# Spreading the rounding of the FFN weights over the attention steps, with the context split, merges and bias moved

**Profiler page.** One profiled execution on the slowest core, in us unless ns is written; L12 is line 12 of the kernel. 1 busy time (PEld: TensorE's weight loads), 2 busy tenths in 40 slices (PEclk: granted clock), 3 DMA queues, 4 the chain that ended last, 5 costly groups with the idle time before them and its releaser, 6 DMA issues.

```text
span 159.8 us, 3578 instructions; the slowest of 8 cores (157.9 to 159.8 us)
## 1 busy us (share of the span) xinstructions
PE 149.6 (94%) x1386; PEld 107.6 (67%) x1386; DVE 105.5 (66%) x285; ACT 73.6 (46%) x185; POOL 26.5 (17%) x42
## 2 busy tenths in 40 slices
PE   4999999995999999995999989999999999999993
PEld 1334855463576779764789767979937986588492
DVE  0247733889709959999998586562425795981882
ACT  3021554750944726619328375165022354536561
POOL 3141000606010401445200000000070004010100
PEclk9999999999999999999999999999999999999999
DMA  3999999999600007994000025003220350000001
GB/s 86 205 262 277 181 260 260 212 340 287 274 10 0 0 8 172 267 314 205 5 8 6 0 33 234 0 0 133 63 71 4 131 131 4 4 2 2 4 0 66
DMA packets 5318, 18.06 MB, mean 113 GB/s; under 512 B 1227, under 2 KB 1619, under 8 KB 4214
## 3 DMA queue, kind: packets, MB, share of 16 engines
q1 hardware_dynamic: 5302, 17.83, 40.0%
HBM read 16.45 MB, written 1.32 MB: 111 GB/s over the span
## 4 chain that ended last, share of the span: by engine, by line
PE 43%; DVE 19%; DMA 14%; issue 11%; SPq 7%; ACT 3%; POOL 0%; POOLq 0%; DVEq 0%; ACTq 0%
DMA ctx_raw<-in_ctxT 14%; PE bank L1151 6%; PE bank L1222 5%; PE bank L1230 4%; PE bank L1174 4%; PE bank L1290 3%; DVE pr L781 3%; PE bank L1203 3%; PE bank L1317 2%; PE bank L1130 2%; SPq L275 2%; SPq L278 2%; PE bank L1190 2%; DVE negmax L766 2%; DVE w_amax L806 1%
## 5 line engine op out<-in xcount | busy, mean ns | idle before, releaser
L513 ACT ACTIVATE pT<-bank 128x512 f32<-128x512 f32 x16 | 9.6, 601 | 12.9 <-PE bank L1203 12.9
L507 ACT ACTIVATE pr<-bank,negmax 128x252 f32<-128x252 f32 x32 | 14.7, 472 | 0.0
L781 DVE TENSOR_SCALAR pr<-pr,rinv 128x252 f32<-128x252 f32 x32 | 13.4, 460 | 0.6
L491 ACT ACTIVATE v<-bank 128x512 f32<-128x512 f32 (+1 forms) x16 | 9.6, 598 | 8.1 <-PE bank L1174 4.2
L482 ACT ACTIVATE kT<-bank 128x504 f32<-128x504 f32 x16 | 9.6, 598 | 6.6 <-PE bank L1151 6.6
L788 DVE COPY oT<-bank 128x256 f32<-128x256 f32 x8 | 3.4, 423 | 13.3 <-PE bank L1222 13.3
L1203 PE MATMUL bank<-ident,pr 128*128 128x128 f32 x64 | 10.2, 281 | 2.0 <-DVE pr L782 1.9
L432 POOL TENSOR_TENSOR rstd<-var,minus_half 128x1 f32<-128x1 f32 (+1 forms) x4 | 2.5, 618 | 55.2 <-DVE var L676 41.9
L1203 PEld LDWEIGHTS bank<-ident,pr 128*128 128x128 f32 x64 | 7.1, 140 | 6.2 <-DVE pr L782 2.8
L505 ACT ACTIVATE pr<-shift 128x8 f32<-128x8 f32 x16 | 3.4, 215 | 17.0 <-DVE shift L768 17.0
L416 POOL TENSOR_TENSOR w_q<-w_raw,w_unit 128x1024 bf16<-128x1024 f32 x4 | 7.7, 1920 | 21.2 <-DVE w_raw L834 21.2
(11 more groups left out here) (163 smaller groups left out, 350.5 us busy)
## 6 DMA issues: line engine op xcount, KB each, us to landing
w_ipa<-in_W_ipa SPq DMA_DIRECT2D x2, 768.0 KB, 19.1
ctx_raw<-in_ctxT SPq DMA_DIRECT2D x2, 514.0 KB, 14.1
a_wq<-in_Wq SPq DMA_DIRECT2D x2, 512.0 KB, 15.1
a_wv<-in_Wv SPq DMA_DIRECT2D x2, 512.0 KB, 14.6
a_wo<-in_Wo SPq DMA_DIRECT2D x1, 1024.0 KB, 12.0
w_raw<-in_w_fc SPq DMA_DIRECT2D x1, 1024.0 KB, 8.6
w_raw<-in_w_proj SPq DMA_DIRECT2D x1, 1024.0 KB, 10.7
b_wq<-in_b_Wq SPq DMA_DIRECT2D x1, 1024.0 KB, 8.1
```

Of the source, the lines that this page charges most:

```text
L491: act.activation(v[j // G % 2][0:m, j % G, :], value_bank(j)[0:m, :], ACT.Copy).then_inc(S["v_done"], 1)
L507: m = act.activation(pr[q][:, b, 0:ORG], s_view[q][:, b, 0:ORG], ACT.Exp, bias=negmax[q][:, 0, b:b + 1], accum_out=sums[q][:, 0, b:b + 1])
L781: dve.tensor_scalar(pr[q][:, b, 0:ORG], pr[q][:, b, 0:ORG], rinv[q][:, 0, b:b + 1], None, ALU.mult)
```

**Timings so far.**

| | before |
|---|---|
| median of 3 runs | 161.5 us (161.23 to 161.83) |
| profiled execution | 162.13 us, span of its slowest core 159.8 us |
| TensorE matmul busy | 149.6 us (94%) |
| VectorE busy | 105.5 us (66%) |
| ScalarE busy | 73.6 us (46%) |
| GpSimd busy | 26.5 us (17%) |
| granted TensorE clock | full in all 40 slices, 1.0 on every core |

**Task.**

```python
q = xn @ Wq + lora(xn);  k, v = ctx[:252] @ Wk, Wv + lora        # 16 heads of 64
out = softmax(q k^T / 8) v  +  softmax(q k_ipa^T / 8) v_ipa      # 252 + 4 keys
x = x + out @ Wo + bo + lora(out)
Q, K, V, R = xn @ Wq + bq, xn @ Wk, xn @ Wv, xn @ Wr + br        # second attention, causal
x = x + softmax(Q K^T / 8 + causal + R . b_nd[distance]) V @ Wproj + bproj
h = gelu(block_quant(xn) @ block_quant(w_fc)^T + b_fc)           # blocks of 32, 3 bits
x = x + block_quant(h) @ block_quant(w_proj)^T + b_proj
```

**Modification.** The kernel computes the same. VectorE's weight rounding gets one piece in each pair of steps: units of piece f in step 2f+2, sums in step 2f+3, transposes in steps 8, 9, 11 and 12. GpSimd's subtraction of piece f waits for the normalisation of step 2f+5. The second tile's context casts go from step 0 to step 2, the second half of the key merges ahead of the first maxima, the second attention's coefficient copy (`r_copy`) to the front of step 13, and the hidden bias and the two identities from step 8 to the end of step 14. The transfers of SyncE are put in an order that fits this.

```diff
--- before.py
+++ after.py
@@ -349,8 +349,6 @@
             for w, key in ((b_wr, "b_Wr"), (b_wq, "b_Wq"), (b_wk, "b_Wk"), (b_wv, "b_Wv")):
                 sp.dma_start(w[:], d[key]).then_inc(S["ld_b"], 16)
 
-            sp.wait_ge(S["fc_part"], 3)
-            sp.dma_start(fcrow_dram.rearrange("n k p -> k n p"), fc_part[:]).then_inc(S["fcrow_stored"], 16)
             image_values(3)
 
             sp.wait_ge(S["nd_zero"], 2)
@@ -358,14 +356,17 @@
                 for h in range(RB):
                     row = q * RH + h * NB
                     sp.dma_start(b_nd[q][row:row + NB, h, :], d["b_nd"]).then_inc(S["ld_nd"], 16)
+            sp.wait_ge(S["v_full"], STEPS)
+            sp.dma_start(b_wp[:], d["b_Wproj"]).then_inc(S["ld_wp"], 16)
+            sp.wait_ge(S["fc_part"], 3)
+            sp.dma_start(fcrow_dram.rearrange("n k p -> k n p"), fc_part[:]).then_inc(S["fcrow_stored"], 16)
+
+            sp.wait_ge(S["wt_done"], 4)
+            skew(0)
             sp.wait_ge(S["fcrow_stored"], 16)
             sp.wait_ge(S["fcrow_zero"], 1)
             for n in range(3):
                 sp.dma_start(fcrow[32 * n:32 * n + 1, :], fcrow_dram[n:n + 1].rearrange("n k p -> n (k p)")).then_inc(S["fcrow_done"], 16)
-
-            sp.wait_ge(S["v_full"], STEPS)
-            sp.dma_start(b_wp[:], d["b_Wproj"]).then_inc(S["ld_wp"], 16)
-            skew(0)
             skew(1)
             sp.wait_ge(S["y_done"], 1)
             sp.dma_start(out[0:P, :], yo[0][:]).then_inc(S["stored"], 16)
@@ -413,6 +414,8 @@
 
                 a, cols, part = weight_piece(f)
                 pool.wait_ge(S["wq_sum"], f + 1)
+
+                pool.wait_ge(S["p_norm"], 2 * f + 6)
                 pool.tensor_tensor(w_q[:, a, cols].rearrange("p (n k) -> p n k", k=BLK), w_raw[:, a, cols].rearrange("p (n k) -> p n k", k=BLK),
                                    w_unit[:, a, part].unsqueeze(2).to_broadcast([P, W_BLOCKS // 2, BLK]), ALU.subtract).then_inc(S["wq_done"], 1)
 
@@ -445,10 +448,8 @@
                     values_low()
                 if i == 3:
                     split_ctx(1)
-                if i in (7, 8):
-                    finish_weights(i - 7)
-                if i in (10, 11):
-                    finish_weights(i - 8)
+                if i % 2 and i >= 9:
+                    finish_weights((i - 9) // 2)
 
             stage_b_zeros()
             inverse_root(3, slice(1, 2))
@@ -966,9 +967,9 @@
             values_low()
             merge("v", 2)
             merge("v", 3)
-            maxima(0)
             merge("k", 2)
             merge("k", 3)
+            maxima(0)
             maxima(1)
             norm(0)
             keys_low(1)
@@ -976,9 +977,6 @@
             for i in range(STEPS):
                 if i:
                     norm(i)
-                if i == 8:
-                    hidden_bias()
-                    lifting_identities()
                 if i == 9:
                     add_bias("a", 0)
                     add_bias("a", 1)
@@ -986,6 +984,7 @@
                     a_residual(0)
                     b_input(0)
                 if i == 13:
+                    r_copy(0)
                     bq_copy(0, 0)
                 if i == 15:
                     bq_copy(0, 1)
@@ -995,8 +994,8 @@
                 if i == 0:
                     merge("q", 2)
                     merge("q", 3)
+                if i == 2:
                     ctx_high(1)
-                if i == 2:
                     weight_units(0)
                 if i == 3:
                     weight_sums(0)
@@ -1004,13 +1003,20 @@
                     weight_units(1)
                 if i == 5:
                     weight_sums(1)
+                if i == 6:
                     weight_units(2)
-                if i == 6:
+                if i == 7:
                     weight_sums(2)
+                if i == 8:
                     weight_units(3)
-                if i == 7:
+                    weight_transposes(0)
+                if i == 9:
                     weight_sums(3)
+                    weight_transposes(1)
+                if i == 11:
+                    weight_transposes(2)
                 if i == 12:
+                    weight_transposes(3)
                     add_bias("b", 0)
                 if i % 2 == 0 and i:
                     head_outputs(i // 2 - 1)
@@ -1020,17 +1026,11 @@
                 if i == 4:
                     merge("o", 2)
                     merge("o", 3)
-                if i == 8:
-                    weight_transposes(0)
-                    weight_transposes(1)
-                if i == 10:
-                    weight_transposes(2)
                 if i == 11:
                     bxnT_copy(0)
-                if i == 12:
-                    weight_transposes(3)
-                if i == 13:
-                    r_copy(0)
+                if i == 14:
+                    hidden_bias()
+                    lifting_identities()
 
             head_outputs(STEPS // 2 - 1)
             a_residual(1)
```

**Predicted.** TensorE was taken to bound the kernel in the sixteen attention steps, with only its gaps to win. The terms -1.95 - 1.70 - 0.81 + 0.9 gave -3.6, a little perhaps returning as waits: 158.1 us, range 156.9 to 159.8.

**After the run.** Run time went down by 2.7%.

The kernel after takes 157.52 us (median; 157.38 to 157.73), before 161.5 us. The ratio is 0.9732, with a 95% interval of 0.9686 to 0.9778: 4.0 us less. The span of the slowest core went from 159.8 to 155.6 us. The granted TensorE clock is full on every core in both profiled executions, so the 4 us are not a faster engine.

A forecast was written before the change was run, and what follows sets the result against it.

The forecast's parts named there:

- Step 1: Gap of 1.95 us before step 1's transposes, waiting for VectorE's normalisation, slowed beside GpSimd's subtractions; counted as gone: -1.95.
- Step 8: Gap of 1.70 us in step 8; about 4 us leaves VectorE ahead of step 7's maxima, so it goes: -1.70.
- Step 12: Small gap of 0.45 us goes, since weight transposes no longer stand ahead of step 11's maxima; part of -0.81.
- The hidden bias: With the lifting identities, 1.64 us of VectorE moved from step 8 to before the last normalisation, delaying its transposes: +0.9.
- Step 14: Small gap of 0.36 us goes, since the bias sum comes ahead of step 13's maxima; part of -0.81.
- The strongest way to the other side: Late casts delay key columns of steps 4 and 5, last normalisation waits longer; 2 us or more each: about 162.

**Why the prediction was right, and where its steps were not.**

The forecast was 158.1 us, in a range of 156.9 to 159.8; measured were 157.52. The main cause is what it named first: VectorE kept TensorE waiting in two places, and the change takes both waits away. Of the 3.93 us between the first and the last transposes, 1.58 come from step 1 and 2.17 from steps 7 and 8. The sizes of the steps below are the time from the transposes of one step to those of the next.

- **Step 1, forecast -1.95, measured -1.58 (right, mis-sized).** Before, GpSimd's subtractions for the second context tile ran beside VectorE's two scalings, which took 2.54 us instead of 0.61. With only GpSimd's split made to wait for that normalisation, and the casts left where they were, the stretch from step 0's to step 1's transposes fell from 4.37 to 2.79 us; with only the casts moved, to 2.80. So the collision was the whole of the common gap, and the change removes it by placing the casts where VectorE waits for a transfer anyway. The size was read on the one core where the gap was 1.95 us, whose casts had also waited 0.42 us for the context's transfer; on the other cores it was 1.43. The Trainium skill, "SBUF — State Buffer", section "SBUF: two separate sides", says that VectorE and GpSimd share a pair of ports which one instruction holds to its end while the other is fully blocked, and that of VectorE's operations those in a two-port mode take it, and those with two inputs from SBUF while GpSimd reads from SBUF. The trace agrees: with the subtractions not held back, one ran beside step 6's scalings, which took 2.09 us and ended 0.4 us behind its end, and a sum with two SBUF inputs, begun 0.66 us before a subtraction ended, took 1.75 instead of 1.21, while maxima read from PSUM stayed at 0.67 beside the subtraction of step 5.
- **Step 8, forecast -1.70, measured -2.00, and -0.17 more in step 7 (right, too small).** The price was only the idle time drawn in front of the row. Spreading the weight rounding alone, with no release, gave the same gain, -2.01 and -0.16. Releasing GpSimd's subtractions later, alone, gave -0.72 and -0.16, and the change without that release has the stretches of the change. So it was mainly the amount of work on VectorE between step 5's and step 7's maxima that made this gap; the collisions were 0.7 us of it while the work stood there, and nothing once it was spread. The amount was misread: two sums and two sets of units stood there before, one of each after, so one piece left and not two, 3.5 us and not about 4. VectorE reaches step 7's maxima 2.4 us sooner, since it then waits 1.10 us for TensorE.
- **Step 12, forecast -0.45, measured -0.75 (old cause as forecast, but not enough to remove it).** I laid this gap to the weight transposes of step 10. The trace of the kernel before bears that out: VectorE waits there 1.55 us for TensorE, so nothing earlier reaches the gap, and then 1.24 us of transposes stand ahead of step 11's maxima. What I missed is that the spread puts other rounding work into steps 8 and 9. With the rounding and transposes spread alone VectorE had no wait left ahead of step 10's copy, and the gap was still there, 0.57 us. With the change kept and only the hidden bias and identities put back in step 8, the stretch was 4.79 us again, against 4.00. So in the new order their 1.64 us run down VectorE's chain through steps 9 and 10 to step 11's maxima, and the gap goes only when they have left too. Taking the transposes alone out of step 10, in the old order, was not tried.
- **The hidden bias, forecast +0.9, measured +1.03 in step 15 (right).** The forecast took the last normalisation to end 0.75 us ahead of its transposes; its rows have 0.68. That the bias "cost nothing" in step 8 holds for the kernel before, and not for the new order, where it would cost 0.79 us in step 12. Its move as a whole therefore costs 1.03 - 0.79 = 0.24 us.
- **Step 14, forecast -0.36, measured -0.43 (right).** The coefficient copy ahead of the maxima lets the bias product start without a gap. Only the traces of before and after show this; it was not tried by itself.
- **Left out: the key merges ahead of the first maxima.** The LoRA products of the queries start without their 0.34 us gap and take 1.13 us instead of 1.75, but ScalarE's exponentials come no sooner, so TensorE waits 1.02 us before step 1's scores. From step 0's scores to step 1's it is 5.83 us before and 5.88 after on the cores read: nothing gained.

That the total came within 0.6 us is in part luck: against its terms the change won 0.37 us less in step 1, 0.47, 0.30 and 0.07 more in steps 7 and 8, 12 and 14, and paid 0.13 more in step 15. These errors have both signs.

The strongest way to the other side, that the late split would hold the key columns, did not come: GpSimd's split ended at 41.8 us and the key columns ran at 43.8, waiting for ScalarE.

The gain of step 1 alone does not show in full in the kernel's time while step 8's gap stays. On the chips of the experiments the kernel before took 162.5 to 162.8 us. With the casts alone moved it took 161.16, although on a core at full clock the first and last transposes were 72.5 us apart instead of the 74.1 of the kernel before. In the executions without a slow die or core, 2 to 7 of the 8 cores of the two kernels that lost only step 1's gap had a clock of 0.989, against 0 to 2 in the kernel before; the profiled ones among them lost 1.5 to 1.6 us each, behind step 8's gap. No core of the kernels without the 1.7 us gap fell below 0.998. That this gap lets the clock fall, and more often when no other gap comes before it, is what these runs suggest; it was not tried apart from them.

**What to carry to other kernels.**

Ask of an engine that is busy two thirds of the time not how much it does but how much stands between two results that the bounding engine needs; moving work past such a result, to where it waits for a transfer or for that engine, gained 1.6 and 2.2 us in two places here. Price a gap from the start of one recurring group to the start of the next, on more than one core: the idle time in front of a row gave 1.70 where 2.17 were to be had, and on one core 1.95 where the stretch on the others gave 1.58. Collisions between VectorE and GpSimd matter only on an operation that somebody waits for; a wait that moves them to another operation earns nothing once the chain has slack, and the steps that take in the moved work lose their own slack: what cost nothing there before, as the hidden bias in step 8, may then be paid several steps later.

**What the runs showed of the hardware.**

- A subtraction of GpSimd (1.92 us) lengthened two scalings of 0.61 us to 2.09, two bias sums of 0.75 to 2.47 and one mask operation of 0.18 to 0.88. A long sum of 1.21, which began 0.66 us before the subtraction's end, took 1.75. Stream transposes of 1.23, a reduction of 1.21 that reads one operand in SBUF, and maxima from PSUM were not lengthened.
- Which engine waits can differ from core to core of one execution: after the change three cores had the bias sums at 2.47 us and the subtraction beside them at 1.96, the other five the bias sums at 0.75 or 0.76 and the subtraction at 2.30. The stretches of the steps were the same.
- A gap of TensorE cost 0.1 to 0.3 us more than the idle time shown: 0.45 us shown in step 12 is 0.75 from transposes to transposes, and 1.71 shown in step 8 is 2.00. Part of it is that drawn rows overlap: with no wait the keys' row starts 0.36 us after the start of the transposes' row, which is drawn 0.60 us long, and behind a wait that overlap is lost.
- The granted clock was not full everywhere: with only GpSimd's context split put later, it was 0.60 on one core over 4 us directly behind a gap of 1.71 us, so part of these 4 us was at 1.2 GHz instead of 2.4, and the step took 8.55 us instead of 6.97. The kernel before in its profiled execution, and core 3 of the run just told, had the same gap at full clock, so the gap alone doesn't decide it. The Trainium skill, "TensorE: Matmul & The Clock Gate", section "What's actually happening", says that the engine's clock is gated by how busy it has been; a gap in front of the fall agrees with that.
